# Small routing steps of a fused attention and mixture-of-experts kernel, moved by half a step to a full step on four engines

## Chip, core and metric

One core of one Trainium2 chip runs the whole program. The metric is the device time of one execution in microseconds (us), as the median of the runs.

## What is computed

Two layers over 1,024 tokens of 256 channels. The first is a recurrence over time per channel (WKV) on the layer-normed input, the second a layer of 32 experts of which each token takes 8, with a cap on the tokens that an expert takes. Cut to what matters:

```python
x = x + wkv(w, u, layernorm(x), ctx)            # 16 x 64 x 256, scan over 64 steps
h = layernorm(x)
probs = softmax(h @ gate_w)                     # 32 experts
w, sel = top_k(probs, 8); w = w / sum(w)
# position of each pair in its expert's list, by token order; pairs at or beyond C = 512 are dropped
g, up = einsum(xg, w_gate), einsum(xg, w_up)
y = einsum(silu(g) * up, w_down)
x = x + sum over a token's experts of w * y
```

## The kernel before, in words

The 1,024 tokens are eight tiles of 128. The first four tiles are worked as units 0 and 1 (two tiles each), the last four as units 2 to 5, one tile each. Tokens 0 to 511 are the first half and 512 to 1,023 the second half of the expert layer. Each half runs over all 32 experts as 24 steps: eight groups of four experts, each with three steps of 128 inner rows. A turn is six steps. Every f32 operand is split into a high and a low part, so each product is done in three terms (high by high, high by low, low by high).

One step on TensorE (PE) is, in the written order: the up product of this step (`project` with part 1, six 128x512 matmuls, L740), on the first step of a group a matmul that spreads the routing weights over rows (`weights`, L747), the gate product of the next step (six more, L740), and the down product of the step before (`down`, L761, twelve 128x256 matmuls). ScalarE (ACT) does the silu (`s_sb`, L590), then rounds `t_sb` to its high part `t_hi` (L597) and splits weights (`whi`, L560). VectorE (DVE) does two gating products per step (L1124 and L1130, both named `t_sb` in the profile). GpSimd (POOL) makes the low parts `t_lo` (L417) and `wlo` (L388).

While the first half's experts run (turns 1 to 3 of half 0, steps 0 to 17), the attention and the routing of units 2 to 5 are done in between, in a cycle of five steps per unit (`CYCLE`, function `cycle`, L242). I call the position in it slot 0 to 4. `back` and `routed` are the unit whose cycle it is, `front` is the next one. Unit 5 has no `front` and ends in slot 2, on the last step of the half. The chain of one unit is: `add_mixed` and statistics (DVE, slot 0), power of the variance (POOL), normalising (ACT, slot 1), `turn_h` (PE, slot 1), `take_h` (ACT, slot 2: `tile_hi`, L531, then the copy `h_hi`, L533), `h_low` (DVE: `tile_lo`, L1048), `logits` (PE, six 128x32 matmuls, L698), `largest` (DVE, L1053), `route_exps` (ACT, L540), `choose` (DVE, the eight largest and the mask), `ranks` (PE, L714 and L715), `weigh` (DVE, ends with the third part at L1090), `turn_parts` (PE, L721) and `take_route` (ACT, L547). `turn_kv`, `exps` and `turn_mixed` (PE, ACT, PE) belong to `front`. POOL's `keep_low` (L401) copies `tile_lo` into `h_lo`, where the second half reads it.

The order is written by hand: in each engine's `turn`, hooks named `tiles` are called at fixed points of a step, and they pick a stage by the slot. Semaphores tie the engines. PE reads the second half's tokens only after all four copies:

```python
elif half == 0 and it == TURNS - 1:
    pe.wait_ge(h_hi_kept, HT)
    pe.wait_ge(h_lo_kept, HT)
    project(n + 1, 1, None, 0, 0, 0, group)
```

POOL's `product_low` waits for `t_hi` of its step before it writes `t_lo` (L414). The weights come by SP's queue and are reloaded when both splits of a slot are done.

## Time and profile before

| | |
|---|---|
| median of 3 runs | 258.81 us (258.54 to 258.93) |
| the profiled execution | 258.54 us |
| its span, first to last instruction | 256.8 us |
| mean granted TensorE clock | 0.980 |
| PE busy | 239.4 us, 93% of the span |
| DVE, ACT, POOL busy | 136.3, 131.7 and 151.2 us |

The units 2 to 5 fill the span from about 64 to 149 us, the second half of the experts the rest. A row of the timeline gives the start, the length, the engine, the line, the operation with output and input, and in brackets how long the engine was idle before and who released it. `bank` is a bank of the matmul's output memory and stands for several buffers. Starts of matmuls in a row are closer together than their lengths, as they overlap in the pipeline.

### The profile page before, as it was taken

Reading aid. Unit: us, or ns where it says so; the run is one execution under the profiler, and the core shown is the slowest. Engines: PE = TensorE matmul, PEld = TensorE weight load, DVE = VectorE, ACT = ScalarE, POOL = GpSimd, SP = SyncE. Lnnn points to the kernel's source line nnn. Section 1 sums busy time; section 2 is a strip of 40 time slices with the busy share of each in tenths; the row PEclk is TensorE's granted clock in tenths of the full one; section 3 lists DMA queues with packets and bytes.
Section 4 is the critical chain, followed back from the end, with each engine's and each line's share of the span. In section 5 each row is a group of like instructions: output and inputs, shape, how many; then the busy total and the mean of one; then the engine's idle time right before and its main releaser. Section 6 shows DMA issues by size and latency. Waiting matters only on the chain.

```text
span 256.8 us, 4299 instructions
## 1 busy us (share of the span) xinstructions
PE 239.4 (93%) x1406; PEld 200.7 (78%) x1406; DVE 136.3 (53%) x349; ACT 131.7 (51%) x242; POOL 151.2 (59%) x140
## 2 busy tenths in 40 slices
PE   5657799899999999999999999999999999999993
PEld 2423689798798887888888778888888888888883
DVE  4598676574749836972886544242424242424243
ACT  1886656535595469358654722253535353434410
POOL 5127742339768694879476232385868586868630
PEclk9858999999999999999999999999999999999999
DMA  6941561000511505060504100001414141600002
GB/s 195 279 130 36 161 177 40 16 0 5 138 46 41 160 12 172 10 177 27 158 28 127 57 4 0 0 0 46 142 49 140 43 140 41 194 33 0 3 0 82
DMA packets 38413, 19.96 MB, mean 78 GB/s; under 512 B 29944, under 2 KB 38392, under 8 KB 38392
## 3 DMA queue, kind: packets, MB, share of 16 engines
q1 hardware_dynamic: 37544, 19.27, 26.3%
q10 hardware_dynamic: 848, 0.43, 0.6%
q8 instruction: 11, 0.18, 0.3%
q14 instruction: 10, 0.08, 0.1%
HBM read 18.65 MB, written 1.05 MB: 77 GB/s over the span
## 4 chain that ended last, share of the span: by engine, by line
PE 81%; DVE 6%; ACT 4%; issue 4%; POOL 2%; DMA 1%; DVEq 0%; POOLq 0%; ACTq 0%
PE bank L740 49%; PE bank L761 25%; PE bank L698 2%; PE bank L747 2%; DMA x_sb<-in_x_dram 1%; ACT normed L501 1%; DVE t_sb L1130 1%; PE bank L657 1%; PE bank L666 1%; PE bank L681 1%; POOL wlo L388 1%; DVE stats L919 1%; POOL rstd L396 1%; ACT bank L490 1%; ACT keys L490 1%
## 5 line engine op out<-in xcount | busy, mean ns | idle before, releaser
L417 POOL TENSOR_TENSOR t_lo<-t_sb,t_hi 128x512 fp32r<-128x512 f32 (+1 forms) x53 | 61.9, 1168 | 76.8 <-ACT t_hi L597 75.0
L740 PE MATMUL bank<-h_hi,whi 128*128 128x512 f32 (+1 forms) x216 | 84.8, 392 | 0.7 <-DVE t_sb L1130 0.5
L388 POOL TENSOR_TENSOR wlo<-raw,whi 128x768 fp32r<-128x768 f32 x42 | 77.3, 1842 | 13.6 <-ACT whi L560 13.2
L740 PE MATMUL bank<-h_hi,wlo 128*128 128x512 f32 (+1 forms) x216 | 79.9, 370 | 0.0
L740 PE MATMUL bank<-h_lo,whi 128*128 128x512 f32 (+1 forms) x216 | 79.7, 369 | 0.0
L597 ACT ACTIVATE t_hi<-t_sb 128x512 fp32r<-128x512 f32 (+1 forms) x54 | 31.4, 582 | 83.9 <-DVE t_sb L1130 83.7
L1124 DVE TENSOR_TENSOR t_sb<-bank,s_sb 128x512 f32<-128x512 f32 (+1 forms) x54 | 34.0, 630 | 75.7 <-PE bank L747 37.6
L761 PE MATMUL bank<-whi,t_hi 128*128 128x256 f32 x192 | 49.8, 291 | 0.7 <-ACT t_hi L597 0.7
L761 PE MATMUL bank<-wlo,t_hi 128*128 128x256 f32 x192 | 48.1, 282 | 0.0
L740 PEld LDWEIGHTS bank<-h_hi,wlo 128*128 128x128 f32 x216 | 40.6, 188 | 7.7
L740 PEld LDWEIGHTS bank<-h_hi,whi 128*128 128x128 f32 x216 | 41.1, 190 | 6.1 <-DVE t_sb L1130 1.0
L740 PEld LDWEIGHTS bank<-h_lo,whi 128*128 128x128 f32 x216 | 40.9, 189 | 5.2
L1130 DVE TENSOR_TENSOR t_sb<-bank,t_sb 128x512 f32<-128x512 f32 (+1 forms) x54 | 34.1, 632 | 10.1 <-PE bank L740 7.4
L560 ACT ACTIVATE whi<-raw 128x768 fp32r<-128x768 f32 x42 | 34.9, 835 | 8.2 <-PE bank L761 7.1
L761 PEld LDWEIGHTS bank<-whi,t_hi 128*128 128x128 f32 x192 | 36.5, 190 | 2.9 <-ACT t_hi L597 1.1
L761 PEld LDWEIGHTS bank<-wlo,t_hi 128*128 128x128 f32 x192 | 36.5, 190 | 1.4
L761 PE MATMUL bank<-whi,t_lo 128*128 128x256 f32 x192 | 32.1, 285 | 0.1
L590 ACT ACTIVATE s_sb<-bank 128x512 f32<-128x512 f32 (+1 forms) x54 | 28.7, 532 | 0.0
L761 PEld LDWEIGHTS bank<-whi,t_lo 128*128 128x128 f32 x192 | 26.9, 192 | 0.3 <-POOL t_lo L417 0.3
L776 PE MATMUL bank<-zeros_bf 128*128 128x512 bf16 x28 | 11.0, 563 | 4.6 <-POOL ident L372 2.6
L776 PEld LDWEIGHTS bank<-zeros_bf 128*128 128x128 bf16 x28 | 3.6, 134 | 10.0 <-issue 4.6
L396 POOL TENSOR_TENSOR rstd<-var,neg_half 128x1 f32<-128x1 f32 (+1 forms) x12 | 7.2, 596 | 4.5 <-DVE var L927 4.5
(112 smaller groups left out, 189.9 us busy)
## 6 DMA issues: line engine op xcount, KB each, us to landing
raw<-in_L_ffn_w_gate_dram SPq DMA_DIRECT2D x14, 384.0 KB
raw<-in_L_ffn_w_up_dram SPq DMA_DIRECT2D x14, 384.0 KB
raw<-in_L_ffn_w_down_dram SPq DMA_DIRECT2D x42, 128.0 KB
out_dram<-x SPq DMA_DIRECT2D x4, 256.0 KB, 2.5
x_sb<-in_x_dram SPq DMA_DIRECT2D x1, 512.0 KB, 7.1
ctx_tile<-in_ctx_dram SPq DMA_DIRECT2D x4, 128.0 KB, 6.4
x_sb<-in_x_dram SPq DMA_DIRECT2D x1, 256.0 KB, 3.3
ctx_sb<-in_ctx_dram SPq DMA_DIRECT2D x1, 256.0 KB, 4.6
```

The costliest lines, as they stand in the source:

```text
L388: pool.tensor_tensor(split_view(wlo, slot, part), raw_parts(slot, part), split_view(whi, slot, part).bitcast(F32), ALU.subtract).then_inc( ...
L396: chain.link(pool.tensor_tensor(rstd[row][:], var[row][:], neg_half[:, 0:u.tiles], ALU.pow))
L417: pool.tensor_tensor(t_lo[k % 2][:, c], t_sb[:, c], t_hi[k % 2][:, c].bitcast(F32), ALU.subtract).then_inc(t_lo_ready, 1)
L490: last = nc.scalar.activation(to[:, rows, :], den_ps[u.slot][:, rows, :], ACT.Exp, bias=shift[:, k:k + 1])
L560: nc.scalar.activation(split_view(whi, slot, part), raw_parts(slot, part), ACT.Copy).then_inc(w_hi_ready, 1)
L590: nc.scalar.activation(s_sb[:, c], g_ps(k)[:, c], ACT.Silu).then_inc(s_ready, 1)
L597: nc.scalar.activation(t_hi[k % 2][:, c], t_sb[:, c], ACT.Copy).then_inc(t_hi_ready, 1)
L740: last = nc.tensor.matmul(ps[:, c], up_weight(w, slot, part, k, j), h[:, k, tokens], start=(i == 0), stop=(i == len(terms) - 1))
L761: return nc.tensor.matmul(y_tile(t), a[odd][:, at:at + P], down_weight(b, slot, j), start=False, stop=stop)
L776: nc.tensor.matmul(bank[6][:], zeros_bf[:, 0:P], zeros_bf[:], start=(i == 0), stop=(i == count - 1))
L1124: nc.vector.tensor_tensor(t1_sb[:, c], w_ps[:, c], s_sb[:, c], ALU.mult).then_inc(t1_ready, 1)
L1130: nc.vector.tensor_tensor(t_sb[:, c], u_ps(k)[:, c], t1_sb[:, c], ALU.mult).then_inc(t_ready, 1)
```

## The change

All five edits move a stage to another hook or another place among its neighbours. The stages themselves stay as they are.

- PE: `logits(routed)` from slot 2, after the up product, to the end of slot 1, behind the down product and `turn_kv`. `turn_parts` from slot 0 of the next unit's cycle, behind the gate product, to the end of slot 4, behind `turn_mixed` (unit 5 has it at the end of slot 2, as before).
- DVE: `largest(routed)` from slot 2, behind the gating products, to slot 1, behind `h_low`.
- ACT: `route_exps(routed)` ahead of `exps(front)` in slot 2.
- POOL: `keep_low(back)` in slot 2 from ahead of `product_low` to behind it.

```diff
@@ POOL
                     for k in range(TURN_STEPS):
-                        if tiles:
-                            tiles[0](it, k)
                         if not (leave_last and k == TURN_STEPS - 1):
                             product_low(steps_before(half, it) + (p or 0) * TURN_STEPS + k, k, p)
                         for stage in beside.get((p or 0, k), []):
                             stage()
                         if tiles:
-                            tiles[1](it, k)
+                            tiles(it, k)
...
-            def tiles_before(it, k):
-                at, back, _, _ = cycle(it, k)
-                if at == 2:
+                elif at == 2:
                     keep_low(back)
@@ ACT
                 elif at == 2:
                     take_h(back)
+                    route_exps(routed)
                     if front:
                         exps(front)
-                    route_exps(routed)
                     fetch_silu(back.n - 1)
@@ PE
                             project(n, half, p, 1, slot, j, group + slot)
-                        if tiles:
-                            tiles[0](it, k)
...
-            def tiles_within(it, k):
-                at, _, routed, _ = cycle(it, k)
-                if at == 2:
-                    logits(routed)
-
             def tiles_beside(it, k):
                 at, back, routed, front = cycle(it, k)
-                if at == 0 and back.n > LATER[0]:
-                    turn_parts(later_routed(back.n - 1))
-                elif at == 1:
+                if at == 1:
                     turn_h(back)
                 elif at == (3 if front else 2):
                     ranks(routed)
 
             def tiles_after(it, k):
-                at, _, routed, front = cycle(it, k)
-                if at == 1 and front:
-                    turn_kv(front)
-                elif at == 4:
-                    turn_mixed(front)
-                elif at == 2 and not front:
+                at, back, routed, front = cycle(it, k)
+                if at == 1:
+                    if front:
+                        turn_kv(front)
+                    logits(routed)
+                elif at == (4 if front else 2):
+                    if front:
+                        turn_mixed(front)
                     turn_parts(routed)
@@ DVE
                 elif at == 1:
                     h_low(back)
+                    largest(routed)
                 elif at == 2:
-                    largest(routed)
                     choose(routed)
```

PE at the end of slot 1 and in slot 2 of unit 3, before. `ident,ctx_tile` is the last of `turn_kv`, the rows with `gate_` are the first half of the logits.

```order
L761 MATMUL bank<-whi,t_lo 128x256 x4
L657 MATMUL bank<-ident,normed 128x128 x2
L657 MATMUL bank<-ident,ctx_tile 128x128 x2
L740 MATMUL bank<-h_hi,whi 128x512
L740 MATMUL bank<-h_lo,whi 128x512
L740 MATMUL bank<-h_hi,wlo 128x512
L740 MATMUL bank<-h_hi,whi 128x512
L740 MATMUL bank<-h_lo,whi 128x512
L740 MATMUL bank<-h_hi,wlo 128x512
L698 MATMUL bank<-gate_hi,tile_hi 128x32
L698 MATMUL bank<-gate_lo,tile_hi 128x32
L698 MATMUL bank<-gate_hi,tile_lo 128x32
```

The same place with the change (line numbers are those of the changed kernel).

```order
L756 MATMUL bank<-whi,t_lo 128x256 x4
L652 MATMUL bank<-ident,normed 128x128 x2
L652 MATMUL bank<-ident,ctx_tile 128x128 x2
L693 MATMUL bank<-gate_hi,tile_hi 128x32
L693 MATMUL bank<-gate_lo,tile_hi 128x32
L693 MATMUL bank<-gate_hi,tile_lo 128x32
L693 MATMUL bank<-gate_hi,tile_hi 128x32
L693 MATMUL bank<-gate_lo,tile_hi 128x32
L693 MATMUL bank<-gate_hi,tile_lo 128x32
L735 MATMUL bank<-h_hi,whi 128x512
L735 MATMUL bank<-h_lo,whi 128x512
L735 MATMUL bank<-h_hi,wlo 128x512
```

The six products of slot 2's up part now stand behind the logits. It is the same for units 2, 4 and 5.

PE at the border between slot 4 of unit 3 and slot 0 of unit 4 (`ident,mixed` is `turn_mixed`), with the change; before, the row `ident_bf,parts` stood twelve products later.

```order
L756 MATMUL bank<-whi,t_lo 128x256 x4
L661 MATMUL bank<-ident,mixed 128x128 x2
L716 MATMUL bank<-ident_bf,parts 96x128
L735 MATMUL bank<-h_hi,whi 128x512
L735 MATMUL bank<-h_lo,whi 128x512
L735 MATMUL bank<-h_hi,wlo 128x512
```

The parts transpose follows `turn_mixed` directly.

POOL around the last step of the first half, before. The `CAST` is `keep_low` of unit 5, the `t_lo` ahead of it is that of step 16, and the first of the five behind it that of step 17.

```order
L396 TENSOR_TENSOR rstd<-var,neg_half 128x1
L397 TENSOR_TENSOR offset<-neg_mean,rstd 128x1
L417 TENSOR_TENSOR t_lo<-t_sb,t_hi 128x512
L401 CAST h_lo<-tile_lo 128x2x128
L417 TENSOR_TENSOR t_lo<-t_sb,t_hi 128x512 x5
```

And with the change:

```order
L396 TENSOR_TENSOR rstd<-var,neg_half 128x1
L397 TENSOR_TENSOR offset<-neg_mean,rstd 128x1
L417 TENSOR_TENSOR t_lo<-t_sb,t_hi 128x512 x2
L401 CAST h_lo<-tile_lo 128x2x128
L417 TENSOR_TENSOR t_lo<-t_sb,t_hi 128x512 x4
```

The copy stands behind the `t_lo` of step 17.

## Rows read from the trace of the kernel before

**Rows 1.** The page: busy time of each engine; one costly group of instructions.
```profile
PE 239.4 (93%) x1406; PEld 200.7 (78%) x1406; DVE 136.3 (53%) x349; ACT 131.7 (51%) x242; POOL 151.2 (59%) x140
...
L761 PE MATMUL bank<-whi,t_hi 128*128 128x256 f32 x192 | 49.8, 291 | 0.7 <-ACT t_hi L597 0.7
```

**Rows 2.** Timeline, unit 3: start, length, engine, line, operation, idle before.
```profile
95.33 0.48 PE L740 MATMUL bank<-h_hi,whi 128*128 128x512 f32 x1
...
96.82 0.42 DVE L1048 TENSOR_TENSOR tile_lo<-bank,tile_hi 128x256 fp32r<-128x256 f32 x1 [3.35 <-ACT tile_hi L531]
...
97.39 0.25 PE L698 MATMUL bank<-gate_hi,tile_hi 128*128 128x32 f32 x1 [0.41 <-DVE tile_lo L1048]
```

**Rows 3.** Timeline, the same places of units 2, 4 and 5.
```profile
71.83 0.48 PE L740 MATMUL bank<-h_hi,whi 128*128 128x512 f32 x1
...
72.44 0.42 DVE L1048 TENSOR_TENSOR tile_lo<-bank,tile_hi 128x256 fp32r<-128x256 f32 x1 [2.59 <-ACT tile_hi L531]
...
119.23 0.48 PE L740 MATMUL bank<-h_hi,whi 128*128 128x512 f32 x1
...
119.52 0.42 DVE L1048 TENSOR_TENSOR tile_lo<-bank,tile_hi 128x256 fp32r<-128x256 f32 x1 [2.81 <-ACT tile_hi L531]
...
142.29 0.39 PE L740 MATMUL bank<-h_hi,whi 128*128 128x512 f32 x1
...
143.68 0.18 PE L698 MATMUL bank<-gate_hi,tile_hi 128*128 128x32 f32 x1
...
144.27 0.49 PE L740 MATMUL bank<-h_hi,whi 128*128 128x512 f32 x1
```

**Rows 4.** Timeline: PE behind the mixed transpose, DVE's last part, spread matmul and gating product.
```profile
85.82 0.48 PE L740 MATMUL bank<-h_hi,whi 128*128 128x512 f32 x1
...
86.26 0.19 DVE L1090 TENSOR_TENSOR parts<-bank,parts 128x32 bf16<-128x32 f32 x1
...
106.75 0.39 PE L747 MATMUL bank<-route,spread 96*128 96x512 bf16 x1
...
107.46 0.69 DVE L1124 TENSOR_TENSOR t_sb<-bank,s_sb 128x512 f32<-128x512 f32 x1
...
109.96 0.48 PE L740 MATMUL bank<-h_hi,whi 128*128 128x512 f32 x1
...
110.47 0.19 DVE L1090 TENSOR_TENSOR parts<-bank,parts 128x32 bf16<-128x32 f32 x1
...
121.31 0.39 PE L747 MATMUL bank<-route,spread 96*128 96x512 bf16 x1
...
121.74 0.69 DVE L1124 TENSOR_TENSOR t_sb<-bank,s_sb 128x512 f32<-128x512 f32 x1 [1.79 <-PE bank L747]
...
133.16 0.48 PE L740 MATMUL bank<-h_hi,whi 128*128 128x512 f32 x1
...
134.18 0.19 DVE L1090 TENSOR_TENSOR parts<-bank,parts 128x32 bf16<-128x32 f32 x1
```

**Rows 5.** Timeline, the last two steps of the first half.
```profile
139.48 0.69 DVE L1130 TENSOR_TENSOR t_sb<-bank,t_sb 128x512 f32<-128x512 f32 x1 [0.88 <-PE bank L740]
...
140.92 1.29 POOL L417 TENSOR_TENSOR t_lo<-t_sb,t_hi 128x512 fp32r<-128x512 f32 x1 [1.44 <-ACT t_hi L597]
...
142.22 0.40 POOL L401 CAST h_lo<-tile_lo 128x256 fp32r<-128x256 f32 x1
...
143.94 0.69 DVE L1130 TENSOR_TENSOR t_sb<-bank,t_sb 128x512 f32<-128x512 f32 x1 [1.18 <-PE bank L740]
...
146.47 0.19 PE L714 MATMUL bank<-mask,earlier 128*128 128x32 bf16 x1 [0.56 <-DVE bank L1070]
```

**Rows 6.** Timeline and windows (stretch, length, five engines, granted clock, DMA, GB/s).
```profile
11.01 1.12 PE L657 MATMUL bank<-ident,normed 128*128 128x128 f32 x4 [1.69 <-ACT normed L501]
...
18.00:21.10 3.10, 3.10 (x10) 1.15 (x8) 2.69 (x10) 1.77 (x4) 1.11 (x2) 0.50 0.27 96
...
21.30:24.00 2.70, 2.23 (x12) 1.07 (x10) 2.18 (x6) 2.31 (x5) 2.62 (x4) 1.00 0.04 12
```

More of the change, by code:

```diff
@@ L442, in tiles_beside @@
                         power(front, front.first_norm)
-            def tiles_before(it, k):
-                at, back, _, _ = cycle(it, k)
-                if at == 2:
+                elif at == 2:
                     keep_low(back)
             for it in range(1, TURNS):
-                turn(0, it, WHOLE, tiles=(tiles_before, tiles_beside), split=(1, 2) if it < TURNS - 1 else (1,))
+                turn(0, it, WHOLE, tiles=tiles_beside, split=(1, 2) if it < TURNS - 1 else (1,))
             turn(1, 0, WHOLE, split=(2,))
@@ L818, in turn @@
                         if tiles:
-                            tiles[1](it, k)
+                            tiles[0](it, k)
                         if half == 0 and first_turn and k == 0:
@@ L834, in turn @@
                         if tiles:
-                            tiles[2](it, k)
+                            tiles[1](it, k)
             pe.sem_inc(down_done, 2)
@@ L876, in tiles_after @@
             def tiles_after(it, k):
-                at, _, routed, front = cycle(it, k)
-                if at == 1 and front:
-                    turn_kv(front)
-                elif at == 4:
-                    turn_mixed(front)
-                elif at == 2 and not front:
+                at, back, routed, front = cycle(it, k)
[6 more added lines that the diff above has]
+                        turn_mixed(front)
                     turn_parts(routed)
             for it in range(1, TURNS):
-                turn(0, it, WHOLE, tiles=(tiles_within, tiles_beside, tiles_after))
+                turn(0, it, WHOLE, tiles=(tiles_beside, tiles_after))
             turn(1, 0, WHOLE)
```

## The prediction, on record before the changed kernel ran

> **What bounds the kernel now.** I read the page first. TensorE (PE) is busy for 93% of the span, the three other compute engines for 51 to 59%, and over the whole run PE waits only 0.7 us ahead of the down products for `t_hi` [rows 1]. So PE's own stream sets the end, and an edit counts only by what it makes PE wait or by a wait it takes away. Second I read PE's timeline over units 2 to 5, one unit per five steps. There PE waits at two places worth naming: 0.41 us ahead of the logits of unit 3, for `tile_lo` [rows 2], and 0.56 us ahead of the ranks of unit 5, for the mask [rows 5]. That is 0.97 us, which is all that any better order around these small steps could give back. Third I read the other engines at the same places, to see when the thing that PE will now ask for earlier is there.
>
> **What moves.** Five things: on PE the logits of a unit go ahead of six 128x512 products (slot 2's up product), to the end of slot 1; on PE the parts transpose goes from slot 0 of the next unit to the end of slot 4; on DVE the maximum goes ahead of slot 2's two gating products; on ACT the routing exponential goes ahead of the four key exponentials; on POOL the copy of `tile_lo` into `h_lo` goes behind slot 2's `t_lo`. No instruction is added or dropped, and SP's queue is not touched. PE takes its matmuls in the written order, so each wait that arises stands on the path in full, unless a later wait shrinks by it.
>
> **Logits, unit by unit.** They need `tile_lo`, and PE started 0.15 us after that ended (97.24 to 97.39) [rows 2]. That chain is ACT's: `t_hi`, a weight split, the silu, `tile_hi`, then DVE's `tile_lo`; none of it moves.
> Unit 2: `tile_lo` ends at 72.86, so the logits can start at 73.01; the products now behind them had started at 71.83 [rows 3]. Cost 1.2 us.
> Unit 3: the logits can start no earlier than the 97.39 at which they do now, and the six products that stood ahead of them (95.33 on [rows 2]) come after. Six such products take 143.68 - 142.29 = 1.4 us [rows 3]. Cost 1.4 us; the 0.41 us of today is inside the wait and is not counted again.
> Unit 4: `tile_lo` ends at 119.94, the logits could start at 120.09, the products start at 119.23 [rows 3]: at most 0.9 us. But PE will come later by the parts wait of the unit before (below, 0.5 us), while the chain to `tile_lo` begins at work before that wait. I take 0.3 us, bounds 0 and 0.9.
> Unit 5: `tile_lo` is done before its copy starts at 142.22, PE is there at 142.29 [rows 3, 5]. Cost 0.
> Together 2.9 us, bounds 2.6 and 3.5.
>
> **Parts transpose, units 2 to 4.** Today it has twelve products between the mixed transpose and itself. Now it follows the mixed transpose directly. The last DVE operation of the parts ends at 86.45, 110.66 and 134.37, where PE went on at 85.82, 109.96 and 133.16 [rows 4]: 0.6, 0.7 and 1.2 us, if PE came no later. It does come later, by the logits waits, and DVE's chain starts its `choose` only some 0.3 us later. What keeps the wait from vanishing is that DVE's first gating product of slot 4 in unit 3 follows PE's spread matmul (L747). It can start 0.43 us after one (121.31 to 121.74), and today it starts 0.71 us after (106.75 to 107.46) [rows 4]: so DVE can gain 0.3 us on PE and no more, and 0.7 becomes about 0.5. I take 0.5 for units 2 and 3, and for unit 4, where the spread matmul stands in slot 2 and ties DVE less, the middle of 0 and 1.2. Together 1.6 us, bounds 0 and 2.5.
>
> **The copy on POOL at the end of the first half.** This is the largest term. PE's next gate product (for the second half) waits for all four copies `h_lo_kept`. Today unit 5's copy runs at 142.22, in POOL's idle time, and PE passes. Now it stands behind `t_lo` of the last step, and that behind `t_hi`, `t_sb` and the up product. Working: logits from 142.29, 0.6 us (144.27 - 143.68 [rows 3]). The up product follows; today it led to `t_sb` 1.65 us after its start (142.29 to 143.94), so now at 142.29 + 0.6 + 1.65 = 144.55 [rows 3, 5]. From the start of `t_sb` to the start of `t_lo` it is 1.44 us (139.48 to 140.92) [rows 5]: 146.0. `t_lo` takes 1.29 us and the copy 0.40 [rows 5]: 147.7, and with a hand-over like the 0.15 us above, 147.85. PE ends its up product at 144.3, so it stands for some 3.5 us. The gate product takes 1.4, so the ranks come at 149.3 where they were at 146.47 [rows 5]. The 0.56 us wait for the mask that stood there is gone, since the mask is ready long before. Cost 2.9 us net; everything behind the ranks (rank, weights by expert, parts, transpose) follows at the same distance. Bounds 2.4 and 3.3, from the hand-overs.
>
> **What costs nothing.** DVE's maximum ahead of the gating products: they need slot 2's up product, which is itself behind the logits. ACT's swap: same work, and `t_hi` of slot 2 has a whole step of PE ahead of its reader; if that cover went, the price would be in the row of 0.7 us [rows 1]. In units 2 to 4 the copy of 0.40 us falls in front of a weight split on an engine busy 59% [rows 1, 5].
>
> **The clock.** PE had a wait of 1.69 us up to 11.01. The granted clock was at 0.50 (1.2 GHz) in the stretch 18.0 to 21.1, in which PE was dense, and at 1.00 (2.4 GHz) from 21.3 [rows 6]. The new stand of 3.5 us is twice that wait. So I count on one fall. Its price is at most half of the 3.1 dense us, 1.55 us, and at least 0, since its low stretch can lie within the stand; I take the middle, 0.8 us, because no row tells how the two will lie.
> The Trainium skill ("TensorE: Matmul & The Clock Gate", Part 1, on the clock gate) says that the throttled state is the default and that activity releases it. This trace agrees, with 0.50 through dense work and 1.00 after it. If the whole release is paid behind the stand, the sum by that rule is 267.8 us; that is rival C.
>
> **Sum.** 2.9 + 1.6 + 2.9 + 0.8 = 8.2 us. The profiled execution took 258.54 us (span 256.8, 1.7 outside it), so it would become 266.7. The median of the three runs is 258.81, 0.27 above: 267.0 us.
>
> **Rivals.**
> B, the clock holds. For it: waits of about 1 us did not bring it down behind 21.3, and one fall in the trace is thin ground. Against it: the wait of 1.69 us. It gives 258.8 + 7.4 = 266.2.
> C, the clock costs its full price, at the boundary, or there and once more at unit 3, where PE stands 2.1 us and then runs six small matmuls. Each full price is 1.55: 267.8 for one, 269.3 for two.
> D, waits that take each other's place. The parts waits vanish, as PE is late enough by the logits waits, and unit 4's logits wait too; then 1.2 + 1.4 + 2.9 = 5.5 and a clock that holds give 264.3. Against it: the spread matmul that ties DVE to PE.
> E, faster. The moved maximum and exponential bring the mask early, and the 0.56 and 0.41 us waits go. It needs `tile_lo` at the moment PE reaches the logits. In unit 3 this means 2 us earlier than in the trace (97.24 against 95.33), and at the boundary a copy that does not follow `t_lo`. It would be 257.8 us. Nothing in the rows moves `tile_lo` ahead.
> F, nothing happens because PE already waits at these spots for the same things: 258.8. PE waits there 0.97 us in all, so it cannot hide 7.
>
> **How the numbers follow.** Forecast 0.38, B 0.29, C 0.20, D 0.08, E 0.03, F 0.02. The range takes in the forecast, B, most of C and the upper part of D: 264.9 to 268.9. A run of this kernel can be told from another to about 0.2%. Faster by more than that: 0.03 (E). Within: 0.02 (F). Slower: 0.95 (all others).
>
> **What would show it.** In the profile after: PE waits ahead of the logits for `tile_lo` of about 1.2, 2.1, 0.3 and 0 us; ahead of the parts transpose of about 0.5 us three times; one of some 3.5 us ahead of the first product behind the up product of the last step of the first half, released by POOL's copy; no wait at the ranks; and a granted clock of 0.50 for some us behind the long one. The second half must keep its length. The prediction is wrong if POOL's copy comes before `t_lo`, if the waits at unit 3 and at the boundary are under 1 us, or if the time outside units 2 to 5 changes.

## The result and the profile after

The changed kernel took 267.2 us (median of 4 runs, 266.94 to 268.24), the kernel before 258.68 us beside it (4 runs, 258.21 to 258.93). The ratio is 1.0339 (95% interval 1.0308 to 1.0371). The forecast was 267.0, range 264.9 to 268.9. The profiled execution took 268.78 us with a span of 267.0, so it lies 1.6 above the median: what its timeline adds up to is more than the median shows.

The page's first row, which answers to that of [rows 1]:

```profile
PE 243.3 (91%) x1403; PEld 203.1 (76%) x1406; DVE 136.0 (51%) x349; ACT 132.7 (50%) x242; POOL 151.2 (57%) x140
```

DVE, ACT and POOL did the work of before in the time of before. PE has the same work too (three records are missing), yet 3.9 us more busy time: its matmuls ran longer somewhere, a sign of the clock. The rest of the 10.2 us by which the span grew is idle time. The waits of PE in units 2 to 5 (line, who was waited for, us in total, times, longest):

```profile
PE bank L735 <- issue: 3.2, 1, 3.2
PE bank L693 <- DVE tile_lo L1036: 2.8, 2, 1.8
PE bank L716 <- DVE parts L1078: 0.9, 3, 0.4
```

Before, this view had 0.6 for the mask, 0.4 for `tile_lo` and 0.2 for parts. PE's timeline, with DVE's row at unit 3; the columns are those of [rows 2]:

```profile
73.33 0.25 PE L693 MATMUL bank<-gate_hi,tile_hi 128*128 128x32 f32 x1 [0.95 <-DVE tile_lo L1036]
...
87.97 0.26 PE L716 MATMUL bank<-ident_bf,parts 128*96 128x128 bf16 x1 [0.43 <-DVE parts L1078]
...
98.95 0.42 DVE L1036 TENSOR_TENSOR tile_lo<-bank,tile_hi 128x256 fp32r<-128x256 f32 x1 [3.35 <-ACT tile_hi L526]
...
99.53 0.25 PE L693 MATMUL bank<-gate_hi,tile_hi 128*128 128x32 f32 x1 [1.82 <-DVE tile_lo L1036]
...
100.27 0.78 PE L735 MATMUL bank<-h_hi,whi 128*128 128x512 f32 x1
...
115.58 0.26 PE L716 MATMUL bank<-ident_bf,parts 128*96 128x128 bf16 x1 [0.28 <-DVE parts L1078]
...
124.48 0.42 DVE L1036 TENSOR_TENSOR tile_lo<-bank,tile_hi 128x256 fp32r<-128x256 f32 x1 [2.19 <-ACT tile_hi L526]
...
125.06 0.26 PE L693 MATMUL bank<-gate_hi,tile_hi 128*128 128x32 f32 x1
```

These answer to [rows 2 to 4]. The logits wait 0.95 us in unit 2 and 1.82 in unit 3. In unit 4 the view has no wait, but they start 0.16 us behind the end of `tile_lo` (124.90), which is the hand-over of [rows 2]: they start when it lets them. The idle time in brackets is counted from the end of the matmul ahead. Before, the product in this place (95.33 in [rows 2]) did not wait for that end, but started 0.24 us sooner:

```profile
95.17 0.40 PE L657 MATMUL bank<-ident,ctx_tile 128*128 128x128 f32 x2
```

So a wait costs some 0.24 us more than its bracket says: 1.2 and 2.1 us for these two.

The first up product behind unit 3's logits reads 0.78 us where that of [rows 2] reads 0.48: the clock has fallen. The end of the first half, which answers to [rows 5]:

```profile
149.26 0.48 PE L735 MATMUL bank<-h_hi,whi 128*128 128x512 f32 x1
...
151.00 0.69 DVE L1118 TENSOR_TENSOR t_sb<-bank,t_sb 128x512 f32<-128x512 f32 x1 [0.75 <-PE bank L735]
...
151.72 0.63 ACT L592 ACTIVATE t_hi<-t_sb 128x512 fp32r<-128x512 f32 x1 [0.18 <-DVE t_sb L1118]
...
152.43 1.26 POOL L417 TENSOR_TENSOR t_lo<-t_sb,t_hi 128x512 fp32r<-128x512 f32 x1 [3.92 <-ACT t_hi L592]
...
153.63 0.40 POOL L401 CAST h_lo<-tile_lo 128x256 fp32r<-128x256 f32 x1
...
154.13 0.47 PE L735 MATMUL bank<-h_hi,whi 128*128 128x512 f32 x1 [3.23 <-issue]
...
156.33 0.25 PE L709 MATMUL bank<-mask,earlier 128*128 128x32 bf16 x1
```

The chain is up product, `t_sb`, `t_hi`, `t_lo`, copy, gate product. The wait is put down to "issue", since the view saw no engine event that ended it. But the gate product starts 0.10 us behind the copy's end at 154.03, and PE's code waits there for `h_lo_kept`. Nothing waits at the ranks. The windows (columns as in [rows 6]) give the clock:

```profile
100.20:103.20 3.00, 3.00 (x9) 2.42 (x9) 0.80 (x2) 2.96 (x7) 0.00 (x0) 0.50 0.32 107
104.00:154.00 50.00, 46.39 (x271) 39.15 (x269) 32.69 (x93) 28.72 (x50) 31.71 (x28) 1.00 0.26 75
154.70:157.80 3.10, 3.10 (x13) 2.39 (x12) 0.95 (x5) 0.60 (x1) 0.00 (x0) 0.50 0.00 0
158.50:162.00 3.50, 3.50 (x20) 2.74 (x19) 1.32 (x2) 0.27 (x1) 0.00 (x0) 1.00 0.02 5
```

There were two falls to 0.50 (1.2 GHz) in this execution: one behind unit 3's wait, one behind the stand. Before, the granted clock was 1.00 (2.4 GHz) from 96 to 104 us and from 143 to 150.

Where the 10.2 us came in, from the same down products (L756, before L761) in both timelines: 0.3 us ahead of unit 2, in code that was not touched; unit 2, 1.2 for the logits and 0.6 for the parts; unit 3, 1.4, 0.5 and 1.5 for the clock; unit 4, 0.25 and 0.45; unit 5, nothing for the logits, 2.85 for the copy and about 1.1 for the clock. Without the clock and the 0.3 that is 7.3 us. Below, "by the traces" means this reading, taken from where units 2 to 5 begin, so that what is lost ahead of them is left out.

### The profile page after: what moved, and what is told of

Same layout as the page of the kernel before. It is cut to its first block, busy times and chain, and to the rows that moved or that the text cites. A ratio compares the mean times of both kernels' runs of the same rounds, so it can differ in the third digit from the quotient of the medians.

```text
span 267.0 us, 4296 instructions
## 1 busy us (share of the span) xinstructions
PE 243.3 (91%) x1403; PEld 203.1 (76%) x1406; DVE 136.0 (51%) x349; ACT 132.7 (50%) x242; POOL 151.2 (57%) x140
## 4 chain that ended last, share of the span: by engine, by line
PE 72%; DVE 11%; issue 7%; ACT 3%; DMA 3%; POOL 2%; ACTq 1%; DVEq 0%; POOLq 0%
PE bank L735 44%; PE bank L756 22%; DMA ctx_sb<-in_ctx_dram 3%; PE bank L693 2%; DVE t_sb L1118 1%; PE bank L742 1%; DVE t_sb L1112 1%; DVE bank L978 1%; ACT s_sb L585 1%; DVE mixed L1017 1%; POOL t_lo L417 1%; ACT t_hi L592 1%; POOL wlo L388 1%; DVE inv L989 1%; POOL rstd L396 1%
## 5 line engine op out<-in xcount | busy, mean ns | idle before, releaser
L388 POOL TENSOR_TENSOR wlo<-raw,whi 128x768 fp32r<-128x768 f32 x42 | 77.3, 1843 | 13.6 <-ACT whi L555 13.3
L756 PE MATMUL bank<-whi,t_hi 128*128 128x256 f32 x192 | 50.3, 293 | 0.7 <-ACT t_hi L592 0.7
L756 PE MATMUL bank<-wlo,t_hi 128*128 128x256 f32 x192 | 48.6, 284 | 0.0
L1118 DVE TENSOR_TENSOR t_sb<-bank,t_sb 128x512 f32<-128x512 f32 (+1 forms) x54 | 34.1, 632 | 13.6 <-PE bank L735 11.0
L756 PEld LDWEIGHTS bank<-whi,t_hi 128*128 128x128 f32 x192 | 36.9, 192 | 2.7 <-ACT t_hi L592 1.1
L756 PEld LDWEIGHTS bank<-wlo,t_hi 128*128 128x128 f32 x192 | 37.0, 193 | 1.5
L756 PE MATMUL bank<-whi,t_lo 128*128 128x256 f32 x192 | 32.1, 284 | 0.1
L756 PEld LDWEIGHTS bank<-whi,t_lo 128*128 128x128 f32 x192 | 26.9, 192 | 0.3 <-POOL t_lo L417 0.3
```

The source lines that it names most:

```text
L388: pool.tensor_tensor(split_view(wlo, slot, part), raw_parts(slot, part), split_view(whi, slot, part).bitcast(F32), ALU.subtract).then_inc( ...
L756: return nc.tensor.matmul(y_tile(t), a[odd][:, at:at + P], down_weight(b, slot, j), start=False, stop=stop)
L1118: nc.vector.tensor_tensor(t_sb[:, c], u_ps(k)[:, c], t1_sb[:, c], ALU.mult).then_inc(t_ready, 1)
```

## The experiments

The runs ask four things. What does each moved stage cost alone (first four)? What does the clock cost (next two)? Does ACT's swap cost anything? And what holds `tile_lo` and the mask late, so that the moves could pay (last five)? Each run is given as its median with the ratio to the kernel before, which ran beside it on the same chip (medians of 258.76 to 258.94). "Above before" means above that median.

### The parts transpose alone

To the kernel before:

```diff
@@ PE, tiles_beside
-                if at == 0 and back.n > LATER[0]:
-                    turn_parts(later_routed(back.n - 1))
-                elif at == 1:
+                if at == 1:
@@ PE, tiles_after, at == 4
                     turn_mixed(front)
+                    turn_parts(routed)
```

> The kernel before with one edit: the parts transpose of units 2 to 4 directly behind the mixed transpose, at the end of slot 4. Here PE is not made late by the logits. Theory (the wait is set by how late PE already is against DVE's chain): the full distances of the rows, 0.6, 0.7 and 1.2 us, so 2.5 us and no fall of the clock: 261.3 us. Rival (the wait is a fixed distance from the spread matmul, whatever comes before): 0.5 us each as in the changed kernel, 1.6 us: 260.4. A second rival (PE has slack there): 258.8.

Measured: 261.29 us (260.78 to 261.71), ratio 1.0093 (1.0076 to 1.011), the size of the first theory. By the traces it is 0.65, 0.74 and 1.23 us, together 2.6. PE's timeline of this kernel:

```profile
87.02 0.26 PE L721 MATMUL bank<-ident_bf,parts 128*96 128x128 bf16 x1 [0.43 <-DVE parts L1089]
...
111.89 0.26 PE L721 MATMUL bank<-ident_bf,parts 128*96 128x128 bf16 x1 [0.52 <-DVE parts L1089]
...
136.34 0.26 PE L721 MATMUL bank<-ident_bf,parts 128*96 128x128 bf16 x1 [1.02 <-DVE parts L1089]
```

The waits are 0.43, 0.52 and 1.02 here, and 0.43, 0.28 and 0.23 in the changed kernel. The theory's reason for the difference, that PE is late there by the logits waits, is not what it hangs on: in the run with the high part early (below) no logits wait at all, and the parts waits are 0.44, 0.30 and 0.23. What those two kernels share, and this one lacks, are the logits and the maximum ahead of slot 2's products. With them DVE chooses, and does its work of slots 2 to 4, earlier against PE. In unit 3 that goes until DVE waits for the spread matmul, in the changed kernel:

```profile
112.32 0.69 DVE L1112 TENSOR_TENSOR t_sb<-bank,s_sb 128x512 f32<-128x512 f32 x1 [1.10 <-PE bank L742]
```

That is the tie which the prediction named. In unit 4 the same gating product starts 2.65 us ahead of PE's mixed transpose in the changed kernel and 1.80 here. These 0.85 us are about what its parts wait is shorter by.

### The logits and the maximum alone

To the kernel before:

```diff
@@ PE, tiles_within
-                if at == 2:
-                    logits(routed)
@@ PE, tiles_after
-                if at == 1 and front:
-                    turn_kv(front)
+                if at == 1:
+                    if front:
+                        turn_kv(front)
+                    logits(routed)
@@ DVE
                     h_low(back)
-                elif at == 2:
                     largest(routed)
+                elif at == 2:
```

> The kernel before with the logits at the end of slot 1 on PE and the maximum at slot 1 on DVE, and nothing else. Theory: waits ahead of the logits of 1.0 to 1.2, 1.8 to 2.1 and 0.7 to 0.9 us (units 2, 3, 4; unit 4's is larger than in the changed kernel, as no parts wait comes before it), of which 0.4 stood there before; cost 3.1 to 3.5 us, and 0 to 1.6 us for a fall of the clock behind unit 3: 261.9 to 263.9. Rival (the earlier maximum gives the mask earlier and takes back the 0.56 us wait of unit 5): 0.6 us less than that.

Measured: 264.3 us (263.5 to 264.82), ratio 1.0206 (1.0184 to 1.0229), 0.4 above the range expected.

```profile
74.06 0.26 PE L698 MATMUL bank<-gate_hi,tile_hi 128*128 128x32 f32 x1 [0.95 <-DVE tile_lo L1048]
...
99.60 0.25 PE L698 MATMUL bank<-gate_hi,tile_hi 128*128 128x32 f32 x1 [1.82 <-DVE tile_lo L1048]
...
125.25 0.25 PE L698 MATMUL bank<-gate_hi,tile_hi 128*128 128x32 f32 x1 [0.62 <-DVE tile_lo L1048]
```

The waits of units 2 and 3 are those of the changed kernel to the hundredth, so the parts transpose has no share in them. Unit 4 waits 0.62 us here, where there no wait is shown. The likely reason is that there the parts wait of unit 3 has made PE 0.5 us later by then; no run takes the two apart. The waits of PE of this kernel still hold the mask:

```profile
PE bank L714 <- DVE bank L1070: 0.6, 1, 0.6
```

The early maximum alone does not bring the mask earlier. By the working of the forecast these waits cost 1.2 + 1.4 + 0.9 = 3.5 us; the run is 5.5 above before. In its profiled execution the granted clock was 0.72 from 100.5 to 103.0 us, and 1.0 us was lost ahead of unit 2, where the code is that of before. Those are the two places where the other 2 us lie: by the traces the fall of the clock in unit 3 cost 1.5. The second may be the clock too, since it was still at 0.50 from 21.3 to 23.0 us, where it was at 1.00 before ([rows 6]), but nothing here tests that.

### The copy alone

To the kernel before, the three edits on POOL:

```diff
@@ POOL
-                        if tiles:
-                            tiles[0](it, k)
                         if not (leave_last and k == TURN_STEPS - 1):
                             product_low(...)
...
-            def tiles_before(it, k):
-                at, back, _, _ = cycle(it, k)
-                if at == 2:
+                elif at == 2:
                     keep_low(back)
```

> The kernel before with one edit: POOL's copy of tile_lo goes behind t_lo of slot 2. Theory (the terms add up, and the stand at the end of the first half belongs to the copy alone): one wait of 3.2 to 3.5 us on PE ahead of the first gate product of the second half, net 2.9 us since the 0.56 us mask wait goes, plus 0 to 1.6 us of clock: 261.6 to 263.2 us. Rival (the stand comes from the whole chain of unit 5, in which the logits' new place delays the last up product): the wait stays under 1.5 us and the time under 260.2 us.

Measured: 264.64 us (263.84 to 265.48), ratio 1.0215 (1.0191 to 1.0239). A miss by 1.4 us: 5.8 above before, where the copy's part of the change is some 4. The timeline of this kernel between the last `t_sb` and the gate product:

```profile
145.34 0.69 DVE L1125 TENSOR_TENSOR t_sb<-bank,t_sb 128x512 f32<-128x512 f32 x1 [1.17 <-PE bank L735]
...
146.16 0.26 ACT L535 ACTIVATE bank<-bank,neg_max 128x32 f32<-128x32 f32 x1 [1.30 <-DVE neg_max L1048]
146.44 1.28 ACT L547 ACT_TABLE_LOAD   x1
...
147.85 0.61 ACT L592 ACTIVATE t_hi<-t_sb 128x512 fp32r<-128x512 f32 x1
148.54 1.26 POOL L417 TENSOR_TENSOR t_lo<-t_sb,t_hi 128x512 fp32r<-128x512 f32 x1 [4.91 <-ACT t_hi L592]
149.74 0.40 POOL L401 CAST h_lo<-tile_lo 128x256 fp32r<-128x256 f32 x1
...
150.24 0.77 PE L735 MATMUL bank<-h_hi,whi 128*128 128x512 f32 x1 [4.42 <-issue]
```

`t_sb` ends at 146.03 but `t_hi` starts at 147.85. With the maximum in its old place, behind `t_sb`, ACT's routing exponential comes after `t_sb` too, and with it a table load of 1.28 us that returns to the silu's table. Only then comes `t_hi`. In the changed kernel the maximum and the exponential come before `t_sb`: ACT is free at 151.54 and `t_hi` follows `t_sb` at once. So the moved logits and maximum make the stand 4.42 - 3.23 = 1.2 us shorter. (The way from `t_sb` to the gate product is shorter by 1.8, but 0.6 of it was filled here by the logits, which still stand behind the up product.) No term of my sum had this apart: the sum took the old distance of 1.44 us from `t_sb` to `t_lo`, which happens to hold in the changed kernel only.

The rest of the miss is elsewhere. This execution lost 1.1 us ahead of unit 2, and its clock was at 0.50 from 148.2 to 154.8 us, which by the traces cost about 1.5 us. And the copy cost 0.3 us in unit 3, where I had put nothing: it stands ahead of a weight split (`wlo`, L388) there, the split ends at 106.53, and PE's next product starts 0.14 us behind it, at 106.67. In the changed kernel PE comes to that place later and does not wait.

### All but the copy

To the changed kernel, the copy back ahead of `product_low`:

```diff
@@ POOL
                     for k in range(TURN_STEPS):
+                        if tiles:
+                            tiles[0](it, k)
...
-                elif at == 2:
+
+            def tiles_before(it, k):
+                at, back, _, _ = cycle(it, k)
+                if at == 2:
                     keep_low(back)
```

> The changed kernel with the copy put back ahead of t_lo. Theory: the 3.2 us wait at the end of the first half is gone, the waits at the logits and the parts stay as they are; 267.2 less 2.9 less up to 1.6 us of clock: 262.7 to 264.3 us. Rival (another link of unit 5 is as late as the copy, so a wait of nearly the same size is left at the ranks or at the parts): above 265.5 us.

Measured: 265.22 us (263.32 to 266.47), ratio 1.0237 (1.0181 to 1.0293), 0.9 above the range. Its profiled execution lost 0.7 ahead of unit 2. Its waits of PE:

```profile
PE bank L698 <- DVE tile_lo L1041: 2.8, 2, 1.8
PE bank L721 <- DVE parts L1083: 1.1, 4, 0.4
PE bank L714 <- DVE bank L1063: 0.6, 1, 0.6
```

The stand is gone and the mask wait is back, unchanged at 0.6. The lowest run of this kernel lies 3.6 us under the lowest of the changed one (263.32 against 266.94), which fits the 2.85 and a share of the clock. By the traces the way across the boundary is 0.2 us longer than before here and 4.0 in the changed kernel, so the copy and the fall of the clock behind it cost 3.8. The runs spread over 3.2 us. In the profiled execution the granted clock was 0.60 from 100.5 to 103.0 us, behind unit 3's wait. The median therefore tells the copy's price less well than the trace does.

### Zero products in the stand

To the changed kernel. The 14 products go into a bank that is overwritten before it is read, so they are added work and nothing else:

```diff
                         elif half == 0 and it == TURNS - 1:
+                            for i in range(14):
+                                nc.tensor.matmul(bank[5][:], zeros_bf[:, 0:P], zeros_bf[:], start=(i == 0), stop=(i == 13))
                             pe.wait_ge(h_hi_kept, HT)
```

> The changed kernel with 14 zero matmuls of 128x512 in bf16 on PE in the wait for the copies at the end of the first half, into a bank that nothing uses there. They last 14 x 0.21 = 3.0 us at 2.4 GHz, inside the wait of 3.2 us. Theory (the clock falls because PE stands): granted clock 1.00 behind the wait, and the time 0.8 to 1.6 us under the changed kernel's, 265.6 to 266.4. Rival (the fall costs nothing, as the stretch behind it waits for DVE's chain anyway): no difference, 267.2. If PE were held up by the filling itself it would be above 267.4.

Measured: 266.8 us (266.16 to 268.48), ratio 1.0301 (1.0273 to 1.0329), 0.4 above the range. Windows of this kernel:

```profile
24.00:40.00 16.00, 13.33 (x94) 12.10 (x93) 10.67 (x40) 9.47 (x19) 11.01 (x12) 0.89 0.50 139
96.00:104.00 8.00, 6.18 (x34) 5.37 (x33) 2.07 (x5) 6.48 (x12) 3.69 (x3) 0.84 0.47 133
154.00:162.00 8.00, 7.62 (x43) 5.62 (x41) 2.73 (x9) 1.10 (x3) 0.80 (x2) 1.00 0.01 3
```

The clock held behind the boundary, as meant, and by the traces the way across it takes 1.1 us less than in the changed kernel. It fell behind unit 3's wait of 1.8 us all the same, and once near 33 us, where the changed kernel's execution had 1.00. So a second place had to be filled before the clock's price could be read.

### Zero products ahead of unit 3's logits too

To the kernel just shown, into the bank of the next up product, which that product starts anew:

```diff
                         turn_kv(front)
+                    if back.n == 3:
+                        pe.wait_ge(s_ready, steps_before(0, it) + k + 1)
+                        for i in range(8):
+                            nc.tensor.matmul(u_ps(k + 1)[:], zeros_bf[:, 0:P], zeros_bf[:], start=(i == 0), stop=(i == 7))
                     logits(routed)
```

> The changed kernel with zero matmuls of 128x512 in both long waits: 8 in the 1.8 us ahead of the logits of unit 3, 14 in the 3.2 us ahead of the first gate product of the second half. Theory (the spread of 1.5 us and more between runs of the changed kernel, and 1 to 3 us of its cost, are falls of the clock behind these two waits): granted clock 1.00 from 40 us on, runs within 0.6 us of each other, and the time that of the waits alone, 265.3 to 266.2. Rival (the clock's falls are hidden behind other engines): 267.2 and the same spread.

Measured: 265.81 us (265.76 to 266.05), ratio 1.0276 (1.026 to 1.0292), within the range. One window from the first units to the end:

```profile
24.00:250.00 226.00, 219.50 (x1313) 186.46 (x1313) 114.30 (x294) 114.64 (x208) 138.92 (x113) 1.00 0.24 68
```

The clock is at 1.00 throughout. The four runs lie within 0.3 us of each other, where those of the changed kernel spread over 1.3. And 265.81 - 258.76 = 7.05 us is what the waits cost without the clock, beside the 7.3 read from the timeline and the 7.4 of the sum. The rest, 267.2 - 265.8 = 1.4 us, is the clock's price in the median. By the traces it was 2.6 in the profiled execution: 1.5 behind unit 3's wait and 1.1 behind the boundary.

### ACT's swap undone

To the kernel with both places filled, where runs spread least:

```diff
                     take_h(back)
-                    route_exps(routed)
                     if front:
                         exps(front)
+                    route_exps(routed)
```

> The changed kernel with both long waits filled (265.81 us, runs within 0.3 us of each other), and ACT's swap undone: the four key exponentials ahead of the routing exponential again, in units 2 to 4. Theory (ACT's swap costs and gives nothing): 265.8 us within 0.3. Rival (the earlier routing exponential is what lets DVE choose early and keeps the parts waits at 0.2 to 0.4 us where the rows had 0.6 to 1.2): the parts waits grow by 0.3 to 0.5 us each, 266.7 to 267.3.

Measured: 266.26 us (265.89 to 266.63), ratio 1.0285 (1.0262 to 1.0307). That is 0.45 above the run with the swap, where I had allowed 0.3. But against 1.0276 the intervals overlap by most of their width, PE's parts waits are the same, 1.1 us over four, and by the traces both kernels lose 7.33 us to before. The swap neither costs nor gives anything that can be measured; a gain by it as the rival had it is out.

### The high part of the tile early

The prediction took the chain to `tile_lo` as given. This run moves its head. To the changed kernel, on ACT, ahead of the weight split:

```diff
@@ ACT, turn
                         step(...)
+                        if behind:
+                            behind(it, k)
                         ahead = k // GT + 1
@@ ACT
                 elif at == 2:
-                    take_h(back)
                     route_exps(routed)
...
+            def take_early(it, k):
+                at, back, _, _ = cycle(it, k)
+                if at == 1:
+                    take_h(back)
```

> The changed kernel with one more edit: ACT takes the high part of h (tile_hi, and its copy to h_hi) at the end of slot 1, behind t_hi and ahead of the weight split and the silu of slot 2, so tile_lo is ready some 2 us earlier. Theory (the logits wait of 1.2 and 2.1 us is ACT's queue ahead of tile_hi): the waits ahead of the logits vanish in all units, which gives 2.8 us and what the clock lost at unit 3 (0 to 1.5): 263.0 to 264.4. The stand for the copy stays at 3.3 us. Rival (tile_lo waits for PE's transpose of h and not for ACT's queue, or the rest of the chain is as late): the waits move to the parts transpose and the time stays above 266.

Measured: 263.81 us (262.9 to 263.99), ratio 1.0182 (1.016 to 1.0204), as expected. Timeline at unit 3:

```profile
95.05 0.37 ACT L526 ACTIVATE tile_hi<-bank 128x256 fp32r<-128x256 f32 x1
...
95.44 0.42 DVE L1042 TENSOR_TENSOR tile_lo<-bank,tile_hi 128x256 fp32r<-128x256 f32 x1 [0.97 <-ACT tile_hi L526]
```

and the waits of PE that are left:

```profile
PE bank L741 <- issue: 3.2, 1, 3.2
PE bank L722 <- DVE parts L1084: 1.0, 3, 0.4
```

`tile_lo` starts at 95.44 where it started at 98.95, and the logits wait nowhere. That the logits waits are ACT's order, a weight split and a silu ahead of `tile_hi`, is shown by this. The stand and the parts waits are untouched by it, though PE is no longer late.

### The early high part with copy and parts transpose in their old places

To the changed kernel: the edit above, `keep_low` ahead of `product_low` again, and `turn_parts` in slot 0 of the next unit again. What is left of the change are the logits, the maximum and ACT's swap.

> The changed kernel with ACT's high part of h at the end of slot 1, ahead of the weight split, and with POOL's copy and the parts transpose back in their old places. Theory (with tile_lo ready when PE reaches the logits, their new place costs nothing, and the mask of unit 5 comes early): no wait at the logits, none at the ranks, so 0.97 to 1.2 us under the kernel before: 257.6 to 257.9. Rival (the mask wait of unit 5 is set by the last up product through t_sb and the choosing behind it, not by the maximum, as the profile of the changed kernel with the copy put back shows 0.60 us there): only the 0.41 us of unit 3 goes, 258.4. If ACT's later split makes the weights late: over 258.8.

Measured: 258.19 us (257.83 to 258.6, 11 runs), ratio 0.9975 (0.9966 to 0.9984): faster than before, by 0.25%. The theory, by which both waits go (257.6 to 257.9), is out, and the rival has it: the waits of PE that are left are

```profile
PE bank L720 <- DVE bank L1071: 0.6, 1, 0.6
PE bank L727 <- DVE parts L1091: 0.2, 1, 0.2
```

Only unit 3's wait of [rows 2] went; the mask's of [rows 5] stayed.

### The early high part and nothing else

To the kernel before, ACT's edit alone:

```diff
@@ ACT, turn
+                        if behind:
+                            behind(it, k)
@@ ACT
                 elif at == 2:
-                    take_h(back)
```

> The kernel before with one edit: ACT takes the high part of h at the end of slot 1. No edit of the change is in it. Theory (the faster kernel of experiment 8 owes its gain to the 0.41 us wait of unit 3 alone, which this edit takes away): 258.2 to 258.4 us, as experiment 8. Rival (its gain came from the early logits): 258.8.

Measured: 258.25 us (257.81 to 258.71, 12 runs), ratio 0.9976 (0.9966 to 0.9987), the gain of the run above. By the traces unit 3 gives 0.65 us in both, the 0.41 of the bracket and the 0.24 that it leaves out. So it is unit 3's wait that pays, and the moved logits and maximum add nothing to it.

### The choosing of unit 5 ahead of the last step's products

The mask waits for DVE's `choose`, which stands behind the last step's two gating products. To the kernel with the early high part and the old places:

```diff
@@ DVE
                     largest(routed)
+                    if not front:
+                        choose(routed)
                 elif at == 2:
-                    choose(routed)
+                    if front:
+                        choose(routed)
```

> Experiment 8 with one more edit: for unit 5, DVE chooses the experts at the end of slot 1, ahead of the gating products of the last step. Theory (the 0.60 us at the ranks and 0.20 us at the last parts transpose come from the order on DVE, in which the choosing stands behind the last t_sb): both waits go, 0.8 us under experiment 8: 257.4 us. Rival (the later t_sb, by some 2 us, makes the t_hi or t_lo of the last step late for the first down product of the second half): a new wait there and 258.2 or more.

Measured: 258.24 us (257.69 to 258.94, 10 runs), ratio 0.9975 (0.9963 to 0.9986). No gain, and 0.8 above what I expected; the rival's number came, but not its wait. The timeline:

```profile
146.26 0.19 PE L720 MATMUL bank<-mask,earlier 128*128 128x32 bf16 x1
...
147.22 0.18 DVE L1082 TENSOR_TENSOR rank<-bank,counts 128x32 f32<-128x32 f32 x1
...
148.82 0.26 PE L727 MATMUL bank<-ident_bf,parts 128*96 128x128 bf16 x1 [0.82 <-DVE parts L1091]
```

The ranks no longer wait, and the wait is found at the next hand-over: `weigh` starts at 147.22, behind both gating products, and the last parts transpose waits for it. The 0.6 us was not removed but moved along the chain.

### The weighing between the last two gating products

To the kernel just shown, `step` on DVE gets a hook between its two products, used once:

```diff
@@ DVE, step
                 nc.vector.tensor_tensor(t1_sb[:, c], w_ps[:, c], s_sb[:, c], ALU.mult).then_inc(t1_ready, 1)
+                if between:
+                    between()
                 dve.wait_ge(t1_ready, n + 2)
...
-                    else:
-                        weigh(routed)
```

> Experiment 11 with one more edit: for unit 5, DVE also computes the weights by expert ahead of the second gating product of the last step (between L1124 and L1130), where in experiment 11 they stood behind it and PE waited 0.82 us for them. Theory: the parts come 0.7 us earlier, the wait ahead of the last parts transpose falls from 0.82 to 0.1 to 0.3 us, and the time to 257.5 to 257.7 us. Rival (the last t_sb, now another 1.4 us later, makes t_hi and t_lo of the last step late for the first down product of the second half): a wait there of over 0.5 us, and 258.2 or more.

Measured: 257.68 us (257.4 to 258.14, 6 runs), ratio 0.9958 (0.9943 to 0.9973), as expected. The timeline of DVE and PE there, and the one wait that PE has left in units 2 to 5:

```profile
145.38 0.19 DVE L1082 TENSOR_TENSOR rank<-bank,counts 128x32 f32<-128x32 f32 x1
...
146.75 0.19 DVE L1091 TENSOR_TENSOR parts<-bank,parts 128x32 bf16<-128x32 f32 x1
...
146.99 0.26 PE L727 MATMUL bank<-ident_bf,parts 128*96 128x128 bf16 x1
```

```profile
PE bank L753 <- ACT route L547: 0.3, 1, 0.3
```

It is the fastest version, ahead of the kernel before by 0.4%, or 1.2 us (1.0 by the traces). That comes near the 0.97 us that the prediction gave as all that a better order could bring. But 0.97 was no bound: by the traces unit 3's wait was worth 0.65 and the waits of unit 5 0.7, of which the new wait for `route` takes 0.3 back.

## Why the prediction came out as it did

**The bound.** Right. PE's stream set the end. Edits on other engines counted only by PE's waits, and the sum of the waits was 7.05 to 7.3 us against 7.4 forecast.

**Logits.** Right in each unit: 1.2, 1.4, 0.25 and 0 us against 1.2, 1.4, 0.3 and 0. The waits came as 0.95 and 1.82 where 1.2 and 2.1 were named; the difference is the 0.24 us that the brackets leave out. Unit 4 was rightly taken low: alone its bracket has 0.62 us, with the parts wait before it none. The 0.3 itself was a choice between bounds of 0 and 0.9, so that it came so close is in part luck.

**Parts transpose.** The sum came out, 0.6 + 0.5 + 0.45 = 1.55 against 1.6, the brackets being 0.43, 0.28 and 0.23 and what they leave out on top. Half of the reason given is right. The spread matmul does tie DVE to PE in unit 3: DVE's first gating product of slot 4 waited 1.10 us for it. The other half, that PE comes later by the logits waits while DVE's choosing hardly does, describes the changed kernel but is not what it hangs on: the parts waits are as short where no logits wait. It hangs on the order, by which DVE gets the logits six products sooner in PE's stream. Without the moved logits and maximum the move costs the whole 2.5 us of the upper bound. For unit 4 this took 1.02 us down to 0.23; the forecast had the middle of its bounds there, so that the sum came out is in part luck. Rival D, in which the parts waits vanish, did not come.

**Copy.** Right as a whole: 2.85 us net against 2.9, a stand of 3.23 us against some 3.5, and no wait at the ranks. One half-sentence in it fails, that the mask "is ready long before". It is early only against the stand: with the copy put back, PE waits 0.6 us for the mask again, as before. And the distance of 1.44 us from `t_sb` to `t_lo` was carried over without asking what ACT would have queued in between. That it held was luck: in the changed kernel nothing is queued there; with the copy alone an exponential and a table load are, and the stand is 4.42 us.

**What costs nothing.** Right for units 2 to 4: undoing ACT's swap changes nothing that can be measured, and no wait of PE names the maximum. At the boundary the maximum's and the exponential's new places are worth 1.2 us of the stand, which the list did not have. And the copy in front of a weight split, listed as free, costs 0.3 us in unit 3 when nothing else has made PE late (the copy alone); in the changed kernel the logits wait covers it.

**The clock.** The term that was mis-sized: 0.8 us forecast, 1.4 measured as the difference that filling both places made. The sum came out all the same, since the waits were 0.1 to 0.35 us less than its 7.4 and the kernel before was 0.1 faster beside this one. One fall was counted. The profiled execution has two, 1.5 and about 1.1 us, the first behind a wait of 1.82 us and six small matmuls. This was rival C's second half, priced at 1.55. The timed runs lie 0.5 to 1.8 us below that execution. If the rest of them is the 265.8 of the filled kernel, they hold 1.1 to 2.4 us of the clock, less than both falls in full. The rule of the Trainium skill ("TensorE: Matmul & The Clock Gate", Part 1) that the throttled state is the default and activity releases it agrees with these rows: 0.50 in the dense 3.0 us from 100.2, and 1.00 throughout once both places were filled. By it in full, twice, the time would have been 269.3 us; the median is 267.2.

**Second half.** It kept its length: no wait of PE arose there, and the granted clock was 1.00 from 158.5.

## What to carry to other kernels

When the bounding engine takes its work in order, ask of each consumer that is moved earlier who produces its input and what stands ahead of that on the producer's queue; if it doesn't move along, the move only buys a wait. Price a wait by the chain as it will be, queue by queue, since its links shift with the other edits: by the traces the three main moves cost 2.6, 5.2 and 5.8 us alone, 13.6 in all, and 9.9 together. The 3.7 between them are parts waits that shrink with the logits moved (1.1), unit 4's logits wait (0.6), and the longer stand, the longer fall and the weight split of the copy alone (1.9). And look for the next hand-over of the same chain before counting a removed wait as gained.

## What was not expected of the hardware

The clock fell behind a wait of only 1.82 us and six small matmuls, much as behind the 1.69 us of [rows 6], while behind the wait of 0.95 us in unit 2 it stayed at 1.00 (73 to 90 us). This came in all four traces in which unit 3's wait stands unfilled (the changed kernel, the logits alone, the copy back, the filled stand), and cost 1.5 us each time. The fall behind the boundary came in all three traces with the stand unfilled; it cost 1.0 to 1.1 us, and with the copy alone, where the clock was at 0.50 for 6.6 us, 1.5.

Runs of one kernel differ: by 1.3 us in the changed kernel and by 3.2 us with the copy back, but by 0.3 us with both waits filled. That falls which come in some executions only make this spread fits, but is not shown: these are four runs each, and the kernel before, which has neither of these long waits, spreads over 0.7 us in the four runs beside the changed kernel and over 1.3 in the 21 of a later batch. Part of the spread arises ahead of unit 2, in code that no edit touches. There the traces lie 0.1 us ahead of the one before to 1.1 us behind it, and in seven of fourteen the clock falls once more between 26 and 37 us. The mean granted clock of a run doesn't help: it does not put the runs in the order of their times (the fastest and the slowest of the changed kernel's five executions have 0.974 and 0.968, the middle one 0.961), and it can miss a fall. The run with the swap undone has a clock of 1.00 from the start, yet three of its zero products at 15.52 us take 1.46 us, as long as the three at 14.94 us in the kernel before, where the clock was 0.50.

A change of table on ACT, 1.28 us in every case seen here, costs nothing where it is off the chain to PE's next product: in the changed kernel both of unit 5 (148.46 and 150.04 us) are over before `t_sb` ends. With the copy alone one lies between `t_sb` and `t_hi`, and the stand is 4.42 us instead of 3.23.
